# Own input buffers for the third and fourth group, one load stream, and new orders for the opening of a graph-and-experts kernel

## The chip, the cores and the metric

One NeuronCore of a Trainium2 chip runs the whole program. The time is the device time of one execution in microseconds (us); the smaller it is, the better. The engines are named as the profile names them: PE is TensorE (PEld its weight loads), DVE is VectorE, ACT is ScalarE, POOL is GpSimd, and SP is SyncE, which only issues transfers here. An engine name with a q behind it (SPq, ACTq, PEq) is that engine's instruction queue.

## The reference

There are 32 graphs of 256 nodes with 128 features each. A layer of graph aggregation is followed by a mixture of eight experts, of which the router picks two for each node (`_layernorm` is (x - mean) / sqrt(var + 1e-5), no scale):

```python
def _L0_gnn_ref(x, adj, eps, W1, b1, W2, b2):
    aggregated = jnp.einsum('bnm,bmd->bnd', adj, x)
    h = (1.0 + eps) * x + aggregated
    h = jax.nn.relu(h @ W1 + b1)
    return h @ W2 + b2
...
logits = tokens @ router_w.T
probs = jax.nn.softmax(logits, axis=-1)
rw, re = jax.lax.top_k(probs, TOP_K)                   # TOP_K = 2 of 8 experts
rw = rw / jnp.maximum(rw.sum(-1, keepdims=True), 1e-12)
...
for e in range(E):
    h = jax.nn.gelu(tokens @ w1[e] + b1[e], approximate=False)
    y = h @ w2[e] + b2[e]
    out = out + combine[:, e:e + 1] * y
...
x = x + _L0_gnn_ref(_layernorm(x), adj, ...)
x = x + _L0_ffn_ref(_layernorm(x), ...)
```

## The kernel before, in words

A group is two graphs, that is 512 tokens, 128 to a partition tile. There are 16 groups, and each passes through the same steps. Every engine has an instruction order written out by hand: an opening for groups 0 and 1 (and the first half of group 2), then `iteration(i)`, which carries four neighbouring groups at once (two iterations written out, a hardware loop, two more written out), then a tail. The engines meet only through semaphores, and each engine takes its instructions strictly in the written order.

The steps of a group n, with the names of functions and tiles:

- `load` (SP): `x_sb` (256 KB) and `adj_sb` (512 KB). Both have two slots, by the parity of the group, so group 2 waits until group 0 has been read by everyone.
- `ln1_stat` (DVE: four statistics, then four aggregations into `mv1`, which must wait until the group before has been normalised), `ln1_rstd` (POOL: `rs`, `nb`), `normalise` (ACT, but DVE for group 0: `xn`).
- `add_self` (POOL, but DVE for group 0): adds (1 + eps) times the identity (`diag`) to the adjacency. `add_bias` (POOL): `xb` = x + b2.
- `adj_transposes` (PE, two halves, into `bankT`), `adjT_copy` (ACT), `aggregate` (PE), `aT_copy` (ACT) and `a_low` (DVE), which split the result into a high and a low part.
- `ffn1` (PE, two halves of three passes), `hidden_relu` (ACT, `hT`), `ffn2` (PE), `first_residual` (DVE, `x1`).
- `ln2_stat` (DVE), `ln2_rstd` (POOL), `z_centre` and `z_scale` (DVE, `z`), `z_transposes` (PE, `bankA`), `z_high` (ACT), `z_low` (DVE), `residual` (POOL).
- `router` (PE), `logits`, `top_two`, `choose` (DVE), `gap_tanh` (ACT), `combine_weights` (DVE for group 0, else POOL), `weight_transpose` (PE), `c_whole_copy` (ACT). `write_row` and `read_rows` (SP) send the weights through DRAM and back into all partitions (`c_bc`). `cT_copy`, `write_lines` and `bias` serve the experts' bias.
- For each expert e: `up` (PE, `bankH`), `gelu` (ACT), `weigh` (DVE: times `c_bc`, into `gc`), `high` (ACT), `low` (DVE), `down` (PE, `bankY`). `yT_copy`, `output_transposes`, `output` and `store` end it.

`keep_busy(bank)` is a dummy product of `ident` with itself on PE; nothing reads it. `w1_sb` and `w2_sb` (512 KB each) are the experts' weights; ACT casts each to its high part and DVE subtracts. `W1_sb`, `W2_sb` (128 KB each) are the graph layer's. The bank `bankY` takes the aggregation, one hidden half and the result of group 1 in the opening.

```python
after(sp, xb_ready, n.count(1, -1))
after(sp, xn_ready, n.count(1, -1))
after(sp, adjT_ps, n.count(GG, -GG))
sp.dma_start(x_sb[:, n.parity], x_view).then_inc(x_in[n.parity], 16)
sp.dma_start(adj_sb[:, n.parity], adj_view).then_inc(adj_in[n.parity], 16)
```

Of the kernel before, what the change touches and what calls it, by code (L numbers as in the profile page):

```python
# [8 lines left out]
ALU = mybir.AluOpType  # L9
ACT = mybir.ActivationFunctionType  # L10
# [8 lines left out]
class Step:  # L19
# [11 lines left out]

    def index(self):
        return self.count(1, 0)
# [6 lines left out]
    def loads(self):  # L40

        fixed = 16 * (self.c // 2 + 1)
        return fixed if self.k is None else self.k * 16 + fixed


def gnn_moe_block(nc, x, adj, eps, W1, b1, W2, b2, router_w, w1, mb1, w2, mb2_rows, out):
# [23 lines left out]
    with ctx:  # L70
# [40 lines left out]
        x_sb = sb("x_sb", [P, 2, T, D])  # L111
        adj_sb = sb("adj_sb", [P, 2, T, N])
# [85 lines left out]
        x_in = [sem(f"x_in{j}") for j in range(2)]  # L198
        adj_in = [sem(f"adj_in{j}") for j in range(2)]
# [54 lines left out]
        CLEARED, CONSTS, DIAG, SETUPS, ROUTE_STEPS = 8, 11, 13, 7, 6  # L254
# [33 lines left out]
        def add_self(unit, eng, n):  # L288
# [3 lines left out]
            eng.wait_ge(adj_in[n.parity], n.loads())  # L292
            graphs = adj_sb[:, n.parity].rearrange("p (g c) m -> p g c m", g=GG)
# [7 lines left out]
        def _(sp):  # L301
# [11 lines left out]
            def load(n, x_view, adj_view):  # L313
# [7 lines left out]
                sp.dma_start(x_sb[:, n.parity], x_view).then_inc(x_in[n.parity], 16)  # L321
                sp.dma_start(adj_sb[:, n.parity], adj_view).then_inc(adj_in[n.parity], 16)
# [38 lines left out]

            sp.dma_start(adj_sb[:, 0], rows(group[0], adj_rows)).then_inc(adj_in[0], 16)
            sp.dma_start(eps1[:], eps.partition_broadcast(P)).then_inc(eps_landed, 16)
            sp.dma_start(x_sb[:, 1], rows(group[1], x_rows)).then_inc(x_in[1], 16)
            sp.wait_ge(adj_in[0], 16)
            sp.dma_start(adj_sb[:, 1], rows(group[1], adj_rows)).then_inc(adj_in[1], 16)
            sp.dma_start(w1_sb[:], w1.rearrange("e d f -> d e f")).then_inc(w1_landed, 16)
            sp.dma_start(W2_sb[:], W2.rearrange("(j p) d -> p j d", p=P)).then_inc(W2_landed, 16)
            sp.dma_start(w2_sb[:], w2.rearrange("e f d -> f e d")).then_inc(w2_landed, 16)
            load(group[2], rows(group[2], x_rows), rows(group[2], adj_rows))  # L370
            load(group[3], rows(group[3], x_rows), rows(group[3], adj_rows))
# [4 lines left out]
            write_lines(group[0])  # L376
            read_rows(group[0], 3)
            write_row(group[1])
            read_rows(group[1], 0)
# [53 lines left out]
        def _(pool):  # L433
# [19 lines left out]
            def add_bias(n):  # L453
# [4 lines left out]
                nc.gpsimd.tensor_tensor(xb[:], x_sb[:, n.parity],  # L458
# [70 lines left out]
            assert const.n == CONSTS  # L529
# [9 lines left out]
            ln1_rstd(group[1])  # L539
            add_self(nc.gpsimd, pool, group[2])  # L540
# [33 lines left out]
        def _(act):  # L574
# [17 lines left out]
            def normalise(n):  # L592
# [6 lines left out]
                for t in range(T):  # L599
                    last = nc.scalar.activation(xn[:, n.parity, t, :], x_sb[:, n.parity, t, :], ACT.Identity,  # L600
                                                bias=nb1[:, t:t + 1], scale=rs1[:, t:t + 1])
# [70 lines left out]
            act.dma_start(x_sb[:, 0], x_rows[:, 0:T, :]).then_inc(x_in[0], 16)  # L672
# [3 lines left out]
            act.dma_start(W1_sb[:], W1).then_inc(W1_landed, 16)  # L676
            act.dma_start(b2_bc[:], b2.partition_broadcast(P)).then_inc(b2_landed, 16)
# [19 lines left out]
            aT_copy(group[1])  # L697
            z_high(group[0])
            hidden_relu(group[1], 0)
# [830 lines left out]
```

## Time and profile before

| | |
|---|---|
| time before, median of 3 runs | 339.16 us (338.9 to 339.2) |
| the profiled execution, its own time | 338.15 us |
| its span, first to last instruction | 336.4 us |
| PE busy | 324.3 us (96%) |
| DVE busy | 290.8 us (86%) |
| ACT busy | 241.9 us (72%) |
| POOL busy | 182.3 us (54%) |
| mean granted clock of TensorE | 0.995 |
| DMA, mean over the span | 158 GB/s |

A busy share is time with an instruction in the engine. Matmuls overlap their neighbours, so the sum of their durations exceeds the time they take: the spacing of starts is the price of one. The 1.75 us between span and time lie around the program.

### The profile page before, as it was taken

The numbers are of one execution on the slowest core, as the hardware profiler recorded it, in microseconds if no ns is written. First come the engines' busy times: TensorE is split into PE (matmuls) and PEld (weight loads), VectorE is DVE, ScalarE is ACT, GpSimd is POOL, SyncE is SP. The second block draws the span as 40 slices with busy tenths as digits, with TensorE's granted clock in tenths as the row PEclk, the third lists the DMA queues.
The fourth block names the chain that finished last, engine by engine and source line by source line (L and its number), as shares of the span: only waits on it lengthen the run. The fifth ranks groups of instructions, "written<-read, shape, count | busy, mean of one in ns | idle before, by whom it ended". The sixth has DMA issues, their size and how long they took to land.

```text
span 336.4 us, 6813 instructions
## 1 busy us (share of the span) xinstructions
PE 324.3 (96%) x1725; PEld 267.7 (80%) x1725; DVE 290.8 (86%) x963; ACT 241.9 (72%) x471; POOL 182.3 (54%) x273
## 2 busy tenths in 40 slices
PE   6989699999999999999999999999999999999995
PEld 2667388888888888888888888888888888878785
DVE  2647688999999989899999989899999989979982
ACT  1264767878687877868787877868877887877740
POOL 5655449192846649192855739193855839172200
PEclk9999979999999999999999999999999999999999
DMA  6811524738174664628182563629183553517082
GB/s 207 240 36 61 189 70 117 236 86 298 36 247 136 191 194 123 228 84 286 45 282 98 173 202 117 240 66 296 53 266 117 186 174 84 193 35 252 12 293 58
DMA packets 39946, 53.04 MB, mean 158 GB/s; under 512 B 2506, under 2 KB 31732, under 8 KB 39924
## 3 DMA queue, kind: packets, MB, share of 16 engines
q1 hardware_dynamic: 39024, 52.31, 48.5%
q10 hardware_dynamic: 900, 0.48, 0.5%
q8 instruction: 9, 0.15, 0.2%
q14 instruction: 13, 0.11, 0.1%
HBM read 47.54 MB, written 4.46 MB: 155 GB/s over the span
## 4 chain that ended last, share of the span: by engine, by line
PE 84%; DVE 5%; DMA 4%; POOL 3%; issue 2%; ACT 1%; ACTq 0%; SPq 0%; DVEq 0%; POOLq 0%
PE bankY L1187 27%; PE bankH L1187 24%; PE bankB L1187 14%; PE bankA L1187 11%; PE bankT L1203 4%; PE bankA L1246 2%; PE bankO L1344 2%; DMA c_bc<-c_row 1%; DMA b_rows<-in_L_gnn_b 1%; DVE gc L987 1%; POOL rs L467 1%; POOL xb L458 1%; DMA c_row<-c_whole 1%; DVE gc_lo L995 1%; PE bankO L1276 1%
## 5 line engine op out<-in xcount | busy, mean ns | idle before, releaser
L651 ACT ACTIVATE g_sb<-bankH,mb1T 128x512 f32<-128x512 f32 x128 | 86.2, 685 | 27.3 <-PE bankH L1187 26.8
L987 DVE TENSOR_TENSOR gc<-g_sb,c_bc 128x512 f32<-128x512 f32 x128 | 86.8, 699 | 1.5 <-issue 1.2
L995 DVE TENSOR_TENSOR gc_lo<-gc,gc_hi 128x512 fp32r<-128x512 f32 x120 | 81.1, 695 | 2.3 <-ACT gc_hi L661 2.3
L661 ACT ACTIVATE gc_hi<-gc 128x512 fp32r<-128x512 f32 x120 | 72.4, 629 | 3.1 <-DVE gc L987 2.0
L1187 PE MATMUL bankH<-zT_hi,w_lo 128*128 128x512 f32 x128 | 55.2, 431 | 0.1
L490 POOL TENSOR_TENSOR gap<-top 128x4 f32<-128x4 f32 x14 | 2.9, 209 | 93.1 <-DVE top L930 93.1
L1187 PE MATMUL bankH<-zT_hi,w_hi 128*128 128x512 f32 x128 | 50.8, 397 | 0.0
L1187 PE MATMUL bankH<-zT_lo,w_hi 128*128 128x512 f32 x128 | 50.7, 396 | 0.0
L1187 PE MATMUL bankY<-gc_hi,w_lo 128*128 128x512 f32 x120 | 49.3, 411 | 0.0
L1187 PE MATMUL bankY<-gc_hi,w_hi 128*128 128x512 f32 x120 | 47.4, 395 | 0.0
L1187 PE MATMUL bankY<-gc_lo,w_hi 128*128 128x512 f32 x120 | 47.2, 393 | 0.0
L1187 PE MATMUL bankA<-adjT,xn 128*128 128x256 f32 x120 | 30.8, 402 | 0.0
L1187 PE MATMUL bankB<-W_sb,hT 128*128 128x128 f32 x240 | 29.3, 275 | 0.9 <-ACT hT L610 0.9
L1187 PEld LDWEIGHTS bankB<-W_sb,hT 128*128 128x128 f32 x240 | 28.1, 192 | 2.4 <-issue 1.3
L475 POOL TENSOR_TENSOR res<-x,z 128x512 f32<-128x512 f32 x16 | 24.7, 1545 | 8.8 <-DVE o_sb L1004 8.0
L1187 PEld LDWEIGHTS bankH<-zT_hi,w_hi 128*128 128x128 f32 x128 | 24.2, 189 | 5.7
L1187 PEld LDWEIGHTS bankH<-zT_hi,w_lo 128*128 128x128 f32 x128 | 24.3, 190 | 5.6 <-ACT g_sb L651 1.8
L1187 PEld LDWEIGHTS bankH<-zT_lo,w_hi 128*128 128x128 f32 x128 | 24.4, 190 | 3.6
L1187 PEld LDWEIGHTS bankY<-gc_hi,w_hi 128*128 128x128 f32 x120 | 22.5, 188 | 5.6
L1187 PEld LDWEIGHTS bankY<-gc_hi,w_lo 128*128 128x128 f32 x120 | 22.6, 189 | 4.6 <-DVE gc_lo L995 0.2
L1187 PEld LDWEIGHTS bankY<-gc_lo,w_hi 128*128 128x128 f32 x120 | 22.6, 188 | 4.6
L600 ACT ACTIVATE xn<-x_sb,nb,rs 128x128 f32<-128x128 f32 x60 | 24.7, 488 | 1.6 <-POOL nb L451 1.6
(149 smaller groups left out, 657.3 us busy)
## 6 DMA issues: line engine op xcount, KB each, us to landing
c_bc<-c_row SPq DMA_DIRECT2D x64, 512.0 KB, 5.5
adj_sb<-in_adj SPq DMA_DIRECT2D x16, 512.0 KB, 8.0
out<-o_sb SPq DMA_DIRECT2D x16, 256.0 KB, 2.3
x_sb<-in_x SPq DMA_DIRECT2D x15, 256.0 KB, 7.1
w_sb<-in_L_ffn_w SPq DMA_DIRECT2D x2, 512.0 KB, 6.0
c_lines<-cT SPq DMA_DIRECT2D x16, 48.0 KB
x_sb<-in_x ACTq DMA_DIRECT2D x1, 256.0 KB, 5.0
c_row<-c_whole SPq DMA_DIRECT2D x16, 16.0 KB, 1.4
```

The lines of the kernel that those rows point to most:

```text
L458: nc.gpsimd.tensor_tensor(xb[:], x_sb[:, n.parity], b2_bc[:].unsqueeze(1).to_broadcast([P, T, D]), ALU.add).then_inc(xb_ready, 1)
L467: nc.gpsimd.tensor_tensor(rs2[:], ve2[:], half[:], ALU.pow).then_inc(rs2_ready, 1)
L475: nc.gpsimd.tensor_tensor(res[:, n.parity], x1[:], z[:], ALU.add).then_inc(res_ready, 1)
L600: last = nc.scalar.activation(xn[:, n.parity, t, :], x_sb[:, n.parity, t, :], ACT.Identity, bias=nb1[:, t:t + 1], scale=rs1[:, t:t + 1])
L651: nc.scalar.activation(g_sb[:, e, :], bankH[e % 2][:], ACT.Gelu, bias=mb1T[:, e:e + 1]).then_inc(g_ready, 1)
L661: nc.scalar.activation(gc_hi[:, e % DEPTH, :], gc[:, e % DEPTH, :], ACT.Copy).then_inc(hi_ready, 1)
L987: nc.vector.tensor_tensor(gc[:, e % DEPTH, :], g_sb[:, e, :], c_bc[:, i.parity, e, :], ALU.mult).then_inc(gc_ready, 1)
L995: nc.vector.tensor_tensor(gc_lo[:, e % DEPTH, :], gc[:, e % DEPTH, :], gc_hi[:, e % DEPTH, :].bitcast(F32), ALU.subtract).then_inc(lo_read ...
L1187: return nc.tensor.matmul(out_ap, lhsT, rhs, start=start, stop=stop)
L1203: last = nc.tensor.transpose(bankT[g][:, c * N + r * P:c * N + (r + 1) * P], adj_sb[:, n.parity, g * NC + r, c * P:(c + 1) * P], ident[:])
L1246: last = nc.tensor.transpose(bankA[:, t * P:(t + 1) * P], z[:, t, :], ident[:])
L1344: last = nc.tensor.transpose(bankO[:, t * P:(t + 1) * P], yT[:, t * P:(t + 1) * P], ident[:])
```

## The change

`x_sb` and `adj_sb` get four slots and semaphores each instead of two. Groups 2 and 3 use slots 2 and 3 (a new property `slot`), all others their parity, as before. SP issues x of group 0 first, then its adjacency, and the transfers of groups 2 and 3 stand among those of the weights, with no wait but the one for group 0's adjacency. `eps` moves to ACT's queue, `W1_sb` and `b2_bc` from it. POOL clears three tiles later, behind the second group's statistics. The written orders of PE, ACT, DVE and POOL up to the first iteration are new, and four of the eight dummy products between them are gone. Outside the hardware loop `ln1_stat` also waits for the aggregation of the group before, which stands ahead of it on the same engine. Inside `iteration` and in the tail nothing moves.

```diff
+    @property
+    def slot(self):
+        return self.c if self.k is None and self.c in (2, 3) else self.parity
...
-        x_sb = sb("x_sb", [P, 2, T, D])
-        adj_sb = sb("adj_sb", [P, 2, T, N])
+        x_sb = sb("x_sb", [P, 4, T, D])
+        adj_sb = sb("adj_sb", [P, 4, T, N])
...
 POOL
-            const(nc.gpsimd.memset(lg[:], LOWEST))
-            const(nc.gpsimd.memset(c_lines[:].bitcast(F32), 0.0))
-            const(nc.gpsimd.memset(zeros[:].bitcast(F32), 0.0))
...
             ln1_rstd(group[0])
-            pool.wait_ge(b2_landed, 16)
-            add_bias(group[0])
             pool.wait_ge(self_added, NC)
             add_self(nc.gpsimd, pool, group[1])
             ln1_rstd(group[1])
+            const(nc.gpsimd.memset(lg[:], LOWEST))
+            const(nc.gpsimd.memset(c_lines[:].bitcast(F32), 0.0))
+            const(nc.gpsimd.memset(zeros[:].bitcast(F32), 0.0))
+            pool.wait_ge(b2_landed, 16)
+            add_bias(group[0])
             add_self(nc.gpsimd, pool, group[2])
             add_bias(group[1])
             ln2_rstd(group[0])
+            ln1_rstd(group[2])
             residual(group[0])
             add_self(nc.gpsimd, pool, group[3])
-            ln1_rstd(group[2])
...
 ACT
             normalise(group[1])
+            aT_copy(group[1])
+            adjT_copy(group[2], 0)
             act.wait_ge(w1_landed, 16)
             nc.scalar.activation(w1_hi[:], w1_sb[:], ACT.Copy).then_inc(w_high, 1)
+            hidden_relu(group[1], 0)
+            hidden_relu(group[1], 1)
+            z_high(group[0])
+            gelu(group[0], 0)
+            gelu(group[0], 1)
+            gelu(group[0], 2)
+            gap_tanh(group[0])
+            adjT_copy(group[2], 1)
+            gelu(group[0], 3)
             act.wait_ge(w2_landed, 16)
             nc.scalar.activation(w2_hi[:], w2_sb[:], ACT.Copy).then_inc(w_high, 1)
...
             z_high(group[1])
             normalise(group[2])
             gelu(group[0], 6)
+            cT_copy(group[0])
+            aT_copy(group[2])
+            gelu(group[0], 7)
...
 PE
             aggregate(group[0])
-            keep_busy(bankH[1])
...
             ffn2(group[0])
-            keep_busy(bankH[1])
             aggregate(group[1])
             adj_transposes(group[2], 0)
             keep_busy(bankH[1])
-            adj_transposes(group[2], 1)
-            keep_busy(bankH[1])
-            z_transposes(group[0])
             ffn1(group[1], 0)
             ffn1(group[1], 1)
+            z_transposes(group[0])
+            ffn2(group[1])
+            up(group[0], 0)
             router(group[0])
```

SP's opening before. The names are tile<-input; `w_sb` stands for both experts' weights, `W_sb` for the graph layer's.

```order
L362 DMA adj_sb<-in_adj 128x4x256
L363 DMA eps<-in_L_gnn_eps 128x1
L364 DMA x_sb<-in_x 128x4x128
L366 DMA adj_sb<-in_adj 128x4x256
L367 DMA w_sb<-in_L_ffn_w 128x8x128
L368 DMA W_sb<-in_L_gnn_W 128x2x128
L369 DMA w_sb<-in_L_ffn_w 128x8x128
L321 DMA x_sb<-in_x 128x4x128
L322 DMA adj_sb<-in_adj 128x4x256
```

SP's opening now.

```order
L369 DMA x_sb<-in_x 128x4x128
L370 DMA adj_sb<-in_adj 128x4x256
L371 DMA W_sb<-in_L_gnn_W 128x256
L372 DMA b_bc<-in_L_gnn_b 128x128
L373 DMA x_sb<-in_x 128x4x128
L375 DMA adj_sb<-in_adj 128x4x256
L376 DMA W_sb<-in_L_gnn_W 128x2x128
L377 DMA x_sb<-in_x 128x4x128
L378 DMA adj_sb<-in_adj 128x4x256
L379 DMA w_sb<-in_L_ffn_w 128x8x128
L380 DMA x_sb<-in_x 128x4x128
L381 DMA adj_sb<-in_adj 128x4x256
```

Group 0's x leads, and the pairs of groups 2 and 3 stand around `w1_sb`, ahead of `w2_sb`.

DVE before, from the second residual of the opening (group 1's) to the first two `weigh` of group 0: group 1's residual, statistics, the subtraction of `w2_sb`, then z, group 3's statistics and `z_low`.

```order
L863 TENSOR_TENSOR x<-bankY,xb 128x512
L872 BN_STATS st<-x 128x6 x4
L875 MEMSET wait_cell 128x2
L877 BN_AGGR mv<-st 128x2 x4
L1057 TENSOR_TENSOR w_lo<-w_sb,w_hi 128x1024
L893 TENSOR_TENSOR z<-x,mv 128x512
L901 TENSOR_TENSOR z<-z,rs 128x512
L829 BN_STATS st<-x_sb 128x6 x4
L834 MEMSET wait_cell 128x2
L836 BN_AGGR mv<-st 128x2 x4
L908 TENSOR_TENSOR zT_lo<-bankA,zT_hi 128x512
L987 TENSOR_TENSOR gc<-g_sb,c_bc 128x512 x2
```

DVE now, from the end of group 0's routing (its weights' low part) to the start of group 1's logits; group 1's residual and statistics stand ahead of that routing.

```order
L983 TENSOR_TENSOR c_parts<-c_parts 128x32
L904 TENSOR_TENSOR z<-x,mv 128x512
L912 TENSOR_TENSOR z<-z,rs 128x512
L840 BN_STATS st<-x_sb 128x6 x4
L845 MEMSET wait_cell 128x2
L847 BN_AGGR mv<-st 128x2 x4
L919 TENSOR_TENSOR zT_lo<-bankA,zT_hi 128x512
L1078 TENSOR_TENSOR w_lo<-w_sb,w_hi 128x1024
L930 COPY lg<-bankB 128x4x8
L932 TENSOR_TENSOR lg<-lg,bankB 128x4x8
```

The subtraction of `w2_sb` moved from ahead of group 1's z to behind its `z_low`; group 3's aggregation still stands ahead of `z_low`.

## Rows read from the trace of the kernel before

**Rows 1.** The page: busy tenths and granted clock in 40 slices.

```profile
PE   6989699999999999999999999999999999999995
PEclk9999979999999999999999999999999999999999
```

**Rows 2.** Busy time in four stretches: stretch, length, PE, PEld, DVE, ACT, POOL, clock, DMA.

```profile
40.00:50.00 10.00, 7.80 (x34) 6.47 (x35) 7.70 (x34) 6.46 (x14) 3.22 (x8) 0.83 0.27 97
50.00:60.00 10.00, 10.00 (x55) 8.24 (x53) 8.90 (x22) 8.19 (x18) 8.34 (x8) 1.00 0.45 138
60.00:80.00 20.00, 20.00 (x111) 16.89 (x111) 19.71 (x64) 15.94 (x33) 11.40 (x17) 1.00 0.61 187
140.00:260.00 120.00, 120.00 (x652) 101.94 (x651) 111.98 (x380) 95.69 (x189) 73.18 (x112) 1.00 0.51 163
```

**Rows 3.** Transfers issued at 0.73 us (two) and 12.31 us: KB, us to landing.

```profile
adj_sb<-in_adj SPq DMA_DIRECT2D x1, 512.0 KB, 4.6
x_sb<-in_x ACTq DMA_DIRECT2D x1, 256.0 KB, 5.0
...
x_sb<-in_x SPq DMA_DIRECT2D x1, 256.0 KB, 2.7
```

**Rows 4.** Timeline of the first 27 us: start, us, engine, work [idle before <-releaser].

```profile
2.79 0.52 POOL L527 MEMSET c_lines<- 128x512 f32 x1
6.42 0.62 POOL L532 TENSOR_SCALAR diag<-ident,eps 128x128 f32<-128x128 f32 x1
6.84 0.27 PE L1355 MATMUL bankO<-ident,rw_sb 8*128 8x8 f32 x1 [1.54 <-DMA b_rows<-in_L_gnn_b]
7.25 2.08 PE L1187 MATMUL bankH<-ident 128*128 128x512 f32 x2
20.14 1.04 ACT L694 ACTIVATE w_hi<-w_sb 128x1024 fp32r<-128x1024 f32 x1
20.70 1.02 PE L1187 MATMUL bankH<-ident 128*128 128x512 f32 x2
20.90 0.69 DVE L863 TENSOR_TENSOR x<-bankB,xb 128x512 f32<-128x512 f32 x1 [4.71 <-PE bankB L1187]
23.78 1.87 POOL L467 TENSOR_TENSOR rs<-ve,half 128x4 f32<-128x4 f32 x1
26.44 0.65 PE L1246 MATMUL bankA<-ident,z 128*128 128x128 f32 x4 [0.39 <-DVE z L901]
```

**Rows 5.** Group 0's `normalise`, by tile: duration ns min/median/max, first and last start.

```profile
L843 DVE TENSOR_SCALAR xn<-x_sb,nm,rs x4: 335/763/1192, 9.4 to 11.9; 128x128 f32<-128x128 f32 x4
```

**Rows 6.** The chain that ended last, in order of time: start, us, what.

```profile
31.08 1.80 PE bankY L1187 x16
...
39.65 2.56 issue
...
55.30 1.40 PE bankY L1187 x6
...
63.59 1.83 PE bankA L1187 x8
```

**Rows 7.** Timeline from 39 to 63 us, columns as in rows 4.

```profile
39.48 1.63 ACT L600 ACTIVATE xn<-x_sb,nb,rs 128x128 f32<-128x128 f32 x4
41.15 0.18 DVE L836 BATCH_NORM_AGGREGATE mv<-st 128x2 f32<-128x6 f32 x1 [2.14 <-issue]
42.20 0.25 PE L1187 MATMUL bankB<-rwT_parts,zT_hi 128*128 128x16 f32 x1 [2.56 <-issue]
50.45 0.40 PE L1187 MATMUL bankY<-gc_hi,w_lo 128*128 128x512 f32 x1
62.33 1.88 DVE L987 TENSOR_TENSOR gc<-g_sb,c_bc 128x512 f32<-128x512 f32 x3
62.64 0.17 PE L1187 MATMUL bankB<-rwT_parts,zT_hi 128*128 128x16 f32 x1
```

**Rows 8.** Stretches behind the wait of PE, columns as in rows 2.

```profile
44.00:45.00 1.00, 1.00 (x4) 0.73 (x4) 0.92 (x14) 0.70 (x2) 0.45 (x2) 0.50 0.00 0
45.00:46.00 1.00, 1.00 (x4) 0.82 (x3) 0.76 (x3) 0.00 (x0) 0.00 (x0) 0.50 0.19 45
47.00:48.00 1.00, 1.00 (x7) 0.83 (x6) 1.00 (x3) 0.64 (x1) 0.84 (x3) 0.83 0.89 279
```

More of the change, by code:

```diff
@@ L826, in ln1_stat @@
                     return
-                dve.wait_ge(x_in[n.parity], n.loads())
+                dve.wait_ge(x_in[n.slot], n.loads())
+                if n.k is None:
+                    after(dve, ln1_stats, n.count(1, 0))
                 for t in range(T):
-                    last = nc.vector.bn_stats(st1[:, t, :], x_sb[:, n.parity, t, :])
+                    last = nc.vector.bn_stats(st1[:, t, :], x_sb[:, n.slot, t, :])
                 last.then_inc(ln1_sub, 1)
@@ L1035, in _ @@
             normalise(group[0])
-            ln1_stat(group[1])
-            dve.wait_ge(W1_landed, 16)
-            split(W1_hi[:], W1_lo[:], W1_sb[:])
-            a_low(group[0])
-            first_residual(group[0])
-            ln2_stat(group[0])
-            z_centre(group[0])
-            dve.wait_ge(w_high, 1)
-            nc.vector.tensor_tensor(w1_lo[:], w1_sb[:], w1_hi[:].bitcast(F32), ALU.subtract).then_inc(w1_split, 1)
-            z_scale(group[0])
-            a_low(group[1])
-            z_low(group[0])
-            ln1_stat(group[2])
-            dve.wait_ge(pool_const, CONSTS)
-            logits(group[0])
-            top_two(group[0], True)
-            choose(group[0])
-            combine_weights(group[0])
-            first_residual(group[1])
-            ln2_stat(group[1])
-            dve.wait_ge(w_high, 2)
-            nc.vector.tensor_tensor(w2_lo[:], w2_sb[:], w2_hi[:].bitcast(F32), ALU.subtract).then_inc(w2_split, 1)
-            z_centre(group[1])
-            z_scale(group[1])
-            ln1_stat(group[3])
-            z_low(group[1])
-            weigh(group[0], 0)
-            weigh(group[0], 1)
-            logits(group[1])
-            top_two(group[1])
-            weigh(group[0], 2)
-            choose(group[1])
-            a_low(group[2])
-            low(group[0], 0)
-            weigh(group[0], 3)
-            low(group[0], 1)
             dve.wait_ge(b2_rows, 16 * (PARTS - 1))
@@ L1077, in _ @@
                                     ALU.subtract).then_inc(mb2_split, 1)
+            dve.wait_ge(W1_landed, 16)
+            split(W1_hi[:], W1_lo[:], W1_sb[:])
+            ln1_stat(group[1])
+            a_low(group[0])
+            ln1_stat(group[2])
+            first_residual(group[0])
+            ln2_stat(group[0])
+            a_low(group[1])
+            z_centre(group[0])
+            z_scale(group[0])
+            dve.wait_ge(w_high, 1)
+            nc.vector.tensor_tensor(w1_lo[:], w1_sb[:], w1_hi[:].bitcast(F32), ALU.subtract).then_inc(w1_split, 1)
+            z_low(group[0])
+            first_residual(group[1])
+            ln2_stat(group[1])
+            dve.wait_ge(pool_const, CONSTS)
+            logits(group[0])
+            top_two(group[0], True)
+            choose(group[0])
+            combine_weights(group[0])
+            z_centre(group[1])
+            z_scale(group[1])
+            ln1_stat(group[3])
+            z_low(group[1])
+            dve.wait_ge(w_high, 2)
+            nc.vector.tensor_tensor(w2_lo[:], w2_sb[:], w2_hi[:].bitcast(F32), ALU.subtract).then_inc(w2_split, 1)
+            logits(group[1])
+            top_two(group[1])
+            choose(group[1])
+            weigh(group[0], 0)
+            a_low(group[2])
+            weigh(group[0], 1)
+            weigh(group[0], 2)
+            low(group[0], 0)
+            weigh(group[0], 3)
+            low(group[0], 1)
             weigh(group[0], 4)
             low(group[0], 2)
+            weigh(group[0], 5)
+            first_residual(group[2])
             low(group[0], 3)
-            low(group[0], 4)
-            first_residual(group[2])
-            weigh(group[0], 5)
             ln2_stat(group[2])
             weigh(group[0], 6)
+            low(group[0], 4)
+            weigh(group[0], 7)
             z_centre(group[2])
             low(group[0], 5)
-            weigh(group[0], 7)
             z_scale(group[2])
@@ L1095, in _ @@
             weigh(group[1], 2)
+            low(group[1], 0)
+            logits(group[2])
             weigh(group[1], 3)
-            logits(group[2])
-            low(group[1], 0)
             def iteration(i):
@@ L1416, in _ @@
             up(group[1], 7)
+            bias(group[0])
             down(group[0], 6)
```

101 lines of the change are left out of this document (44 added, 57 removed).

## The prediction, made before the changed kernel was run

> **What bounds the kernel now.** I read the page first, for the engine that is never idle and for where it is idle after all; then the busy time by stretch, then the chain and the timeline of the first 63 us, then the transfers. The page shows PE at 9 or more tenths in nearly every slice, with gaps only in the first six slices and at the end [rows 1]. The stretches say it sharper: from 50 us on PE is busy for all of its time, 120.00 of 120.00 us in the middle, with DVE close behind at 111.98 [rows 2]. So the middle has the length of PE's work, and the change adds and removes nothing there. What an edit of the opening can give is one number: how much earlier PE starts the first iteration, that is `router` of group 2, at 62.5 us (its first product is drawn at 62.64, behind the load of its weights) [rows 7]. From there on the same work follows in the same order. So I work out that one start anew, from checkpoints of before.
>
> In the opening PE is held by others: it waits 1.54 us for the small weights, 0.39 us for `z` of group 0 [rows 4], and 2.56 us for the low half of z of group 1 [rows 6, 7]. That last wait has a clear cause. DVE stands in `ln1_stat` of group 3, whose aggregation may not overwrite `mv1` before ACT has normalised group 2 (39.48 to 41.1), so DVE idles 2.14 us, and `z_low` of group 1, on which `router` waits, stands behind it [rows 7]. Behind this wait PE's granted clock is 0.50 from about 44 to 47.4 us [rows 8], the lower of its two levels (1.2 instead of 2.4 GHz); these 3.4 us do the work of 1.7.
>
> **The change, checkpoint by checkpoint.** Prices are start-to-start spacings with the full clock: an `up`, a `down` or a half of `ffn1` 0.70 (two take 1.40), `aggregate` 1.83, `ffn2` 1.80 [rows 6]; a 128x512 operation of DVE 0.63 (three in 1.88) [rows 7]; a cast of expert weights 1.04 on ACT [rows 4].
>
> *Up to the first residual (before: 20.90).* x of group 0 shared the DMA engines with its adjacency and took 5.0 us; x alone took 2.7 [rows 3]. Put first it should land at about 3.4 instead of 5.7. `eps` and the small weights no longer stand behind 512 and 256 KB on their queues; a landing 2.5 to 4.5 us after issue puts `diag` at 4.3 instead of 7.04 and the small weights at about 5.2 instead of 6.8 [rows 3, 4]. The statistics of group 0 then end on POOL near 7.0. DVE adds the diagonal at 5.3 (the adjacency lands as before), does its five small set-up steps, and normalises group 0 from 7.2 to 8.6, not from 9.4 to 12.2. PE: two dummies end at 5.2, small transposes, dummy, eight transposes, dummy, all at the low level as before (a dummy took 2.08 us there, 1.02 later [rows 4]), and `aggregate` of group 0 from about 10.3 to 11.8 or 12.3. DVE has meanwhile mb2, the split of W1 and group 1's statistics, to about 12; `a_low` of group 0 ends at 13.2, `ffn1` at 14.6, the two relus at 15.7, `ffn2` at 17.7. First residual: 17.85, 3.05 us earlier. Its cover is DVE itself: both `a_low`'s input and DVE's queue are ready within 0.5 us of each other, so neither alone can give more. POOL's three fills (about 1 us, the long one 0.52 [rows 4]) and `add_bias` of group 0 now stand behind group 1's statistics (14.0), and end at 16.4: hidden by `ffn2` with 1.4 us to spare. The dummy removed behind `aggregate` lies in PE's wait for DVE and gives nothing.
>
> Here a rule bears on one row. The four operations of group 0's `normalise` took 335 to 1192 ns each, 2.8 us in all, while POOL ran `xb` and the diagonal of group 1 beside them [rows 5]. The Trainium skill, page "SBUF — State Buffer", section "Who interferes with whom", says that VectorE and GpSimd share a pair of ports as an exclusive lock, so that the later instruction is blocked for the whole of the other. By that rule the four take 4 x 0.335 = 1.4 us once POOL is idle; by the row's own sum they would take 2.8 again, and the first residual would come 0.4 us later than I say. I take the short one, since the shortest of the four is 335 ns.
>
> *To z of group 0 on PE (before: 26.44).* The dummy behind `ffn2` is gone (about 0.9) and `aggregate` of group 1 runs 17.7 to 19.6. DVE: residual 18.5, statistics 19.8, then `a_low` of group 1 at 20.4 to 21.1, which now stands ahead of `z_centre` (to 21.8). That costs nothing as POOL works on `rs` then: `add_bias` of group 1 to 19.9, `rs` at about 22.0 (1.87 before, beside DVE [rows 4]). z ends at 22.7, its transposes start at 22.85: 3.6 us earlier.
>
> *To z of group 1 on PE (before: 38.29).* `ffn1` of group 1 runs 21.2 to 22.6, the relus wait for the cast of w1 (to 22.0; w1 itself should land near 14) and end at 23.4, `ffn2` runs 23.5 to 25.4 and not 31.08 to 32.9 [rows 6]. In exchange `up` 0 starts at 25.4, `router` of group 0 at 26.1, not 28.6. Group 1's residual and statistics then lie on DVE in the time in which it would wait for that router. Routing of group 0: logits 27.6, top two 28.1 to 29.5, weights ready at 30.7 (the tanh behind three gelus is at 29.4, not late). z of group 1 by DVE at 30.7 to 32.1; POOL's `rs` for it is ready near 30. Start of its transposes: 32.1, 6.2 us earlier.
>
> *To the start of group 1's router (before: 42.20).* ACT: fourth gelu 30.7, cast of w2 31.7, row of weights copied 31.9 (one cast later than it could be), two gelus 33.2, `z_high` 33.8, `normalise` of group 2 to 35.4. The stall is still there, since the order on both engines is the same: DVE aggregates at 35.45, `z_low` ends at 36.65. Router: 36.7, 5.5 us earlier; PE, with two `up` left, idles 2.8 us instead of 2.56.
>
> *To the first down (before: 50.45).* With the full clock: router to 37.6, `aggregate` of group 2 to 39.4. DVE: subtraction of w2 (1.2) to 37.9, logits, top two, choose 39.8, `weigh` 40.4, `a_low` of group 2 at 41.0. `ffn1`, `up`, `ffn1` to 43.15; two `weigh` and `low` to 42.8. First `down`: 43.2, 7.3 us earlier. The broadcast of group 0's weights, issued from 33.4 on, is there by 38 to 41 and is not late.
>
> *To the first iteration (before: 62.5).* PE has from there 7 more `down`, the first, and 6 `up` at 0.70, `ffn2` 1.80, transposes 0.55 and the bias 0.23: 12.5 us, to 55.7. DVE has 17 operations at 0.63 and 1.3 of statistics, 12.0 us from 42.8 to 54.8: 0.9 us of slack. Start: 55.7, 6.8 us earlier with the clock at the full level throughout. But the wait of 2.8 us is as long as the one behind which the clock fell, and little work of size lies about it, so I assume the same fall again: 3.4 us at 0.50, 1.7 us lost in `aggregate` of group 2 and what follows, of which PE recovers nothing. Start: 57.4.
>
> Sum: 62.5 - 57.4 = 5.1 us. On the profiled execution's own 338.15 that gives 333.05; the median of the runs shown is 1.0 us above it, so 334.1.
>
> **The rivals.** Changes within 0.2% (0.7 us) can't be told from none here.
>
> (A, forecast, 0.62) 331.8 to 335.8 about 334.1. The low end is the case without the fall of the clock (332.3) and 0.5 us less on the first checkpoints; the high end adds the 0.4 of the normalise and 1.3 of small waits that my spacings leave out (DVE idled 2.3 of 10 us between 40 and 50 [rows 2], and I allow it nearly nothing there).
>
> (B, half of it comes, 0.20) 335.8 to 338.4, at 336.8. Each engine is now packed, and one late hand-over gives back 2 to 3 us. The likeliest is the broadcast for group 1: its row is copied on ACT near 46.9, written, and read from 49.5; at some 4 us to landing it is there at 53.5, when DVE wants its first `weigh` at about 53.3. By the same count it was some 2.6 us early before. If the reads take 6 us (beside two more of them and a load of 768 KB) DVE is held 2.2 us and PE 1.3, and with the fall of the clock and the small waits this is 336.8. Against it: DMA is idle from 41 on.
>
> (C, slower, 0.12) 341. PE's clock. Four of the dummies go, and between 12 and 32 us PE has waits of 0.6, 1.1, 0.7 and 0.3 us. If they leave the clock at 0.50 there, each microsecond of it costs half of one on the path; from 12 to 28 us that is 8 us, of which about 1 lies under waits: 334.1 + 7 = 341. It decides from 10 us at the low level on, where the gain of 5.1 is gone. For it: the dummies stand exactly at PE's waits, and one wait of 2.56 us was enough for a fall [rows 7, 8]. Against it: the wait of 0.39 us at 26 us brought no fall before [rows 4], and the early stretch is now more dense, not less. The Trainium skill, page "TensorE: Matmul & The Clock Gate", Part 1, says that the clock is throttled by default and that only sustained activity releases it; the trace agrees in the dummies of 2.08 and 1.02 us [rows 4].
>
> (D, no change, 0.06) The transfers of groups 2 and 3 were never late before: x of group 2 lands at 15.0, and nothing above waited for it. If the new orders give nothing either, since the stall of 2.56 us (kept) absorbs every earlier start, the time is 339.
>
> **How the numbers follow.** The forecast is A's. Range: A and B without B's last microsecond, 331.8 to 337.4, hold 0.62 + 0.17, near 8 in 10. Faster is A and B, 0.82; same D, 0.06; slower C, 0.12.
>
> **What would show it.** Right: first residual near 17.9, z of group 0 on PE near 22.9, of group 1 near 32, a PE wait of about 2.8 us up to 36.7, first `down` near 43 to 45, first iteration near 57.4, and PE busy without a break from then on. Wrong: a granted clock of 0.50 for several microseconds before 32 us; PE waiting inside the first iteration; `a_low` of group 2 or `weigh` of group 1 waiting for a transfer; x of group 0 landing at 5 us still.

## The result, and the profile after

The changed kernel takes 335.6 us (median of 4 runs, 334.77 to 336.45) against 339.12 us for the kernel before: a ratio of 0.9887, interval 0.9856 to 0.9918. In a later set of runs on one chip it took 335.54 us, ratio 0.9859 (0.9828 to 0.9890). It is 3.5 us faster, where 5.1 were forecast, and 1.5 us above the predicted 334.1. The profiled execution took 336.45 us with a span of 334.7, the slowest of its four, so it shows only 1.7 us against the 338.15 of before.

The page after, busy tenths of PE and its granted clock in 40 slices of 8.4 us, to be held against [rows 1].

```profile
PE   5989799999999999999999999999999999999995
PEclk9999779999999999999999999999999999999999
```

The clock now has two slices at 7 instead of one. The same four stretches as in [rows 2], same columns:

```profile
40.00:50.00 10.00, 9.82 (x39) 7.60 (x39) 8.13 (x28) 6.21 (x12) 5.06 (x8) 0.74 0.23 93
50.00:60.00 10.00, 9.19 (x46) 7.33 (x45) 9.96 (x24) 8.03 (x18) 5.68 (x8) 1.00 0.73 229
60.00:80.00 20.00, 20.00 (x111) 16.98 (x110) 19.04 (x62) 15.61 (x31) 11.62 (x17) 1.00 0.57 189
140.00:260.00 120.00, 120.00 (x654) 101.96 (x653) 112.47 (x376) 95.30 (x190) 74.43 (x111) 1.00 0.51 163
```

The middle is as before, PE 120.00 of 120.00 us. The difference between the two profiled executions is the start of the first iteration, `router` of group 2: 1.9 us earlier, for a time 1.7 us shorter. The checkpoints in the timeline of the changed kernel (start, us, engine, work, idle before), which answer to [rows 4, 7]:

```profile
7.16 0.27 PE L1366 MATMUL bankO<-ident,rw_sb 8*128 8x8 f32 x1 [1.85 <-DMA b_rows<-in_L_gnn_b]
12.09 1.97 PE L1198 MATMUL bankA<-adjT,xn 128*128 128x256 f32 x8
20.11 0.69 DVE L874 TENSOR_TENSOR x<-bankB,xb 128x512 f32<-128x512 f32 x1 [0.25 <-PE bankB L1198]
24.79 0.60 PE L1257 MATMUL bankA<-ident,z 128*128 128x128 f32 x4
34.14 0.66 PE L1257 MATMUL bankA<-ident,z 128*128 128x128 f32 x4
37.24 0.17 DVE L847 BATCH_NORM_AGGREGATE mv<-st 128x2 f32<-128x6 f32 x1 [2.38 <-issue]
38.29 0.25 PE L1198 MATMUL bankB<-rwT_parts,zT_hi 128*128 128x16 f32 x1 [1.97 <-issue]
39.86 3.76 PE L1198 MATMUL bankA<-adjT,xn 128*128 128x256 f32 x8
47.33 0.40 PE L1198 MATMUL bankY<-gc_hi,w_lo 128*128 128x512 f32 x1
55.08 0.50 PE L1198 MATMUL bankH<-zT_hi,w_lo 128*128 128x512 f32 x1 [0.81 <-ACT g_sb L662]
60.75 0.17 PE L1198 MATMUL bankB<-rwT_parts,zT_hi 128*128 128x16 f32 x1
```

| checkpoint | before | forecast | after |
|---|---|---|---|
| first residual | 20.90 | 17.85 | 20.11 |
| z of group 0 on PE | 26.44 | 22.85 | 24.79 |
| z of group 1 on PE | 38.29 | 32.1 | 34.14 |
| router of group 1 | 42.20 | 36.7 | 38.29 |
| first `down` | 50.45 | 43.2 (full clock) | 47.33 |
| first iteration (first product) | 62.64 | 57.4 | 60.75 |

Two parts give less than forecast: the first, to the first residual (0.8 us gained instead of 3.05), and the way behind group 1's router, where the lead shrinks from 3.9 to 1.9 us. Of these 2.0 us, 0.8 go between that router and the first `down` and 1.2 from there to the first iteration. Between the first residual and the router the new orders gain 3.1 us against 2.5 forecast.

**The first step.** The first transfers of the changed kernel: those issued at 0.74 us, then the adjacency at 1.23 us (KB, us to landing), which answer to [rows 3].

```profile
x_sb<-in_x SPq DMA_DIRECT2D x1, 256.0 KB, 4.9
eps<-in_L_gnn_eps ACTq DMA_DIRECT2D x1, 0.5 KB, 4.6
...
adj_sb<-in_adj SPq DMA_DIRECT2D x1, 512.0 KB, 5.9
```

x, first in its queue, lands at 5.65 us, no earlier than before (5.7), and the adjacency at 7.1 instead of before 5.4, when SP issued the next. The small weights let PE go at 7.16 instead of 6.84, though x was no longer ahead of them. The traffic shows how: rate in 40 slices of the first 10 us (0.25 us each), before the change:

```profile
GB/s 0 0 0 0 0 0 0 86 225 322 123 35 100 289 367 383 375 359 314 164 112 279 350 352 371 328 254 190 180 238 283 324 338 338 311 320 340 332 328 299
```

And with the change:

```profile
GB/s 0 0 0 0 0 0 0 102 176 96 39 17 51 90 100 117 148 201 254 344 377 371 381 371 373 342 322 299 268 158 49 23 33 106 205 283 373 381 369 356
```

Nothing moves before 1.75 us, both kernels fall near 2.9 us (to 35 GB/s before, to 17 with the change), and the changed one climbs back slowly: 148 GB/s at 4 us against 375.

**Behind the router.** Granted clock in four stretches of the changed kernel, columns as in [rows 8].

```profile
38.00:38.50 0.50, 0.21 (x2) 0.24 (x2) 0.50 (x2) 0.00 (x0) 0.00 (x0) 0.94 0.98 328
39.00:40.00 1.00, 1.00 (x6) 1.00 (x6) 0.33 (x1) 0.00 (x0) 0.00 (x0) 0.50 1.00 389
44.00:45.00 1.00, 0.91 (x3) 0.18 (x1) 0.71 (x2) 1.00 (x4) 0.00 (x0) 0.50 0.00 0
45.00:46.00 1.00, 0.91 (x4) 0.81 (x5) 1.00 (x2) 1.00 (x3) 0.85 (x2) 0.87 0.00 0
```

The clock stands at 0.50 from 38.4 to about 45.2 us, 6.8 us where it was 3.4 before the change. Group 2's aggregation takes 3.2 us between starts (39.86 to 43.06) instead of the 1.83 of [rows 6]. That is the loss of 0.8 us up to the first `down`. The 1.2 us behind it are not the clock's: from the first `down` to the first iteration the profiles with all the new orders take 13.4 to 13.5 us, whether the clock fell (`e1_x_on_act`) or not (`e5_dummies`, `e8_w2_first`), against 12.2 before. In all of them but `e2_stat_late`, whose low clock lies in this stretch, PE waits 0.75 to 0.92 us there for a gelu.

### The profile page after: what moved, and what is told of

It reads as the page before. It is cut to its first block and busy times, and to the rows that moved or that the text cites. A ratio compares the mean times of both kernels' runs of the same rounds, so it can differ in the third digit from the quotient of the medians.

```text
span 334.7 us, 6802 instructions
## 1 busy us (share of the span) xinstructions
PE 321.4 (96%) x1717; PEld 267.4 (80%) x1717; DVE 290.0 (87%) x963; ACT 241.1 (72%) x471; POOL 179.6 (54%) x273
## 5 line engine op out<-in xcount | busy, mean ns | idle before, releaser
L1006 DVE TENSOR_TENSOR gc_lo<-gc,gc_hi 128x512 fp32r<-128x512 f32 x120 | 82.4, 706 | 1.9 <-ACT gc_hi L672 1.9
```

What stands on the lines that cost most here:

```text
L1006: nc.vector.tensor_tensor(gc_lo[:, e % DEPTH, :], gc[:, e % DEPTH, :], gc_hi[:, e % DEPTH, :].bitcast(F32), ALU.subtract).then_inc(lo_read ...
```

## The experiments

All ratios are to the kernel before, on the chip of the same set. `e1_x_on_act`, `e2_stat_late`, `e3_stream_only` and `e4_orders_only` ran on one chip, `e5_dummies`, `e6_after`, `e8_w2_first` and `e9_old_first` on another, the other three on a third. The kernel before took 339.54, 340.20 and 339.30 us on them, so across chips the ratios are to be compared and not the times.

**Half of the change each.** In `e3_stream_only` the slots, semaphores and transfers of the change stand in the kernel before:

```diff
-        x_sb = sb("x_sb", [P, 2, T, D])
+        x_sb = sb("x_sb", [P, 4, T, D])
...
-            sp.dma_start(adj_sb[:, 0], rows(group[0], adj_rows)).then_inc(adj_in[0], 16)
+            sp.dma_start(x_sb[:, 0], rows(group[0], x_rows)).then_inc(x_in[0], 16)
+            sp.dma_start(adj_sb[:, 0], rows(group[0], adj_rows)).then_inc(adj_in[0], 16)
...
-            load(group[2], rows(group[2], x_rows), rows(group[2], adj_rows))
-            load(group[3], rows(group[3], x_rows), rows(group[3], adj_rows))
```

> The kernel before with the buffers, semaphores and the transfers of the change (four slots, one stream, x first, eps on ACT's queue), but with the old orders of PE, ACT, DVE and POOL. If the loads bring nothing by themselves: 338.9 to 339.4, as before; if the slow start of the single queue costs, 339.5 to 340.5; if the loads are what counts, 336 to 337.

Measured: 338.73 us, 0.9961 (0.9935 to 0.9986). In its profile PE again waits 2.56 us ahead of group 1's router, the clock behind it stands at 0.50 for 6.8 us, and the first iteration starts at 62.67 (62.64 before the change). `e4_orders_only` is the reverse: the changed kernel with those lines as before.

> The changed kernel's orders of PE, ACT, DVE and POOL with the old two slots and the old transfers (groups 2 and 3 load when groups 0 and 1 have been read). If the orders need the early loads: POOL stands in add_self of group 2 until its adjacency lands near 21 us, z of group 0 comes 1 to 2 us later than in the changed kernel, and the time is 336.5 to 340. If the buffers are not needed: 335 to 335.6, or less, since the old first transfers are quicker.

Measured: 338.31 us, 0.9958 (0.9935 to 0.9981). Each half gives 0.4%, the two together 1.1 to 1.4% (0.9887 and 0.9859 in the two sets). That they give more together than the sum of the halves is likely and not beyond the noise: two halves of 0.4% multiply to 0.992, whose own interval is about 0.3% to either side. The timeline of `e4_orders_only` shows what the orders need the loads for:

```profile
18.23 0.37 SPq L326 DMA_DIRECT2D x_sb<-in_x  x1
18.64 0.51 SPq L327 DMA_DIRECT2D adj_sb<-in_adj  x1
20.87 0.87 DVE L836 BATCH_NORM_STATS2 st<-x_sb 128x6 f32<-128x128 f32 x4 [5.88 <-DMA x_sb<-in_x]
22.17 0.66 DVE L870 TENSOR_TENSOR x<-bankB,xb 128x512 f32<-128x512 f32 x1
22.49 1.41 POOL L301 TENSOR_TENSOR adj_sb<-adj_sb,diag 128x256 f32<-128x256 f32 x2 [4.29 <-DMA adj_sb<-in_adj]
```

The new DVE order has group 2's statistics ahead of the first residual, so a late x of group 2 holds the residual up to 22.17, 2 us later than in the changed kernel, and POOL stands 4.3 us. The place was not the one I had expected (POOL alone), the direction was. PE then waits 2.56 us for that adjacency (at 23.95), with a fall of the clock of 3.4 us behind it. Rival D, that early loads change nothing, is half true: alone they gave 0.4%, and the new orders rest on them.

**The first transfers.** `e1_x_on_act`:

```diff
-            sp.dma_start(x_sb[:, 0], rows(group[0], x_rows)).then_inc(x_in[0], 16)
...
+            act.dma_start(x_sb[:, 0], x_rows[:, 0:T, :]).then_inc(x_in[0], 16)
             act.dma_start(eps1[:], eps.partition_broadcast(P)).then_inc(eps_landed, 16)
```

> The changed kernel with one edit: group 0's x is again the first transfer of ACT's queue (eps behind it), so SP's queue opens with the adjacency. Theory Q (the first transfers are slow because nearly all bytes stand in one queue): the adjacency lands by 5.4 us as before the change instead of 7.15, PE's first aggregation ends 1 to 1.5 us earlier, and the time falls by 0.7 to 1.5 us against the changed kernel (335.6), to about 334.5. Rival R (the slow start is the chip's own, whatever the queue): adjacency at 7 us again, time within 0.4 us of the changed kernel's.

Measured: 336.63 us, 0.9899 (0.9865 to 0.9933) against 0.9887 and 0.9859 for the changed kernel: no gain. `e9_old_first` puts all first transfers back, W1 and b2 at the end of ACT's queue, and keeps the rest of the stream:

```diff
             sp.dma_start(adj_sb[:, 0], rows(group[0], adj_rows)).then_inc(adj_in[0], 16)
-            sp.dma_start(W1_sb[:], W1).then_inc(W1_landed, 16)
-            sp.dma_start(b2_bc[:], b2.partition_broadcast(P)).then_inc(b2_landed, 16)
+            sp.dma_start(eps1[:], eps.partition_broadcast(P)).then_inc(eps_landed, 16)
```

> The changed kernel with the first transfers as they were before the change (adjacency, eps and group 1's x on SP's queue; x, the small weights, W1 and b2 on ACT's, W1 and b2 last), and the rest of the stream as changed. Theory M (W1 and b2 between the adjacency and the next x delay the adjacency, since transfers issued close together land close together): adjacency at 5.4 instead of 7.15 us, group 1's adjacency near 9.6 instead of 10.6, first residual at 19.0 to 19.5 instead of 20.1, time 0.5 to 1 us below the changed kernel's. Rival N (PE and DVE there wait for the small weights and eps, whose landing is the same): no difference.

Measured: 335.67 us, 0.9869 (0.9833 to 0.9905), the changed kernel's own (335.54). Yet the adjacency did land earlier, as SP's next issue shows (it waits for that landing; 7.14 in the changed kernel):

```profile
5.45 0.37 SPq L373 DMA_DIRECT2D adj_sb<-in_adj  x1
9.47 2.05 DVE L854 TENSOR_SCALAR xn<-x_sb,nm,rs 128x128 f32<-128x128 f32 x4 [0.70 <-POOL nb L460]
9.78 1.40 POOL L303 TENSOR_TENSOR adj_sb<-adj_sb,diag 128x256 f32<-128x256 f32 x2 [0.43 <-DMA adj_sb<-in_adj]
```

In `e1_x_on_act` that issue is at 5.64. So a landing 1.5 to 1.7 us sooner is had either way, and bought nothing measurable. x landed at 5.8 (`e9_old_first`) and 5.9 us (`e1_x_on_act`), the small weights were there at 7.0 and 7.5, and PE's chain starts from those. The other two lines show a second reason: with its adjacency there sooner, POOL adds the diagonal of group 1 from 9.8 us on, beside group 0's `normalise`, which takes 2.05 us here and 1.85 in `e1_x_on_act`, against 1.12 in the changed kernel, where POOL starts at 10.74. So the aggregation, at 11.57 and 12.17, could not have started before 11.52 and 11.90, where `normalise` ended. First residual: 19.73 and 20.13. Rival N holds for the time; theories Q and M are right on the adjacency's landing and wrong on the time. The Trainium skill, page "Trainium Kernel Development and Optimization", section "Key Constraints", says that transfers from all queues run on the same 16 engines, so that issuing from several engines at once saves issue time alone. The time agrees (335.67 against 335.54); the landing does not: with x moved to the second queue alone, the adjacency, issued 0.5 us sooner, landed 1.5 us sooner.

**The clock in the first 13 us.** In its profiled execution `e8_w2_first` (below) had group 0's aggregation at 10.23, the seven others with the same code of PE ahead of it at 11.57 to 12.81. The rows, first of the changed kernel:

```profile
7.40 0.24 PE L1368 MATMUL bankO<-ident,b_rows 2*128 2x2 f32 x1
7.57 2.08 PE L1198 MATMUL bankH<-ident 128*128 128x512 f32 x2
9.44 1.87 PE L1214 MATMUL bankT<-ident,adj_sb 128*128 128x128 f32 x8
```

Then of `e8_w2_first`:

```profile
7.27 0.20 PE L1368 MATMUL bankO<-ident,b_rows 2*128 2x2 f32 x1
7.40 1.12 PE L1198 MATMUL bankH<-ident 128*128 128x512 f32 x2
8.36 1.04 PE L1214 MATMUL bankT<-ident,adj_sb 128*128 128x128 f32 x8
10.23 1.97 PE L1198 MATMUL bankA<-adjT,xn 128*128 128x256 f32 x8
```

Same work, half the time. `e2_stat_late`, `e6_after`, `e9_old_first` and `e1_x_on_act` began at the full level and fell back within 2 us. PE had idled 1.8 to 2.5 us ahead of the small weights in all of them. `e11_four` fills that wait:

```diff
             pe.wait_ge(pool_const, 2)
             keep_busy(bankH[1])
             keep_busy(bankH[1])
+            keep_busy(bankH[1])
+            keep_busy(bankH[1])
```

> The changed kernel with four instead of two dummy products at the start and nothing else. Theory E: group 0's aggregation at 10.3, first residual near 18.3 instead of 20.1, and against the changed kernel (335.5) 1 to 2 us less, 333.5 to 334.5. Rival G (the later fall of the clock, behind PE's wait for group 1's z, takes it back): first residual earlier, first iteration not, time 335 to 335.6. Rival F (dummies in the way): 335.5 to 336.5.

Measured: 333.93 us, 0.9828 (0.9786 to 0.9871), against 0.9859 (0.9828 to 0.9890) for the changed kernel. The dummies ended late, and the clock was full behind them:

```profile
1.54 6.64 PE L1198 MATMUL bankH<-ident 128*128 128x512 f32 x8 [1.54 <-POOL ident L528]
8.11 0.22 PE L1368 MATMUL bankO<-ident,rw_sb 8*128 8x8 f32 x1
8.38 1.12 PE L1198 MATMUL bankH<-ident 128*128 128x512 f32 x2
11.21 1.97 PE L1198 MATMUL bankA<-adjT,xn 128*128 128x256 f32 x8
```

First residual 19.26, where theory E had 18.3. The four dummies ran at the low level (6.64 us) and let the small transposes start at 8.11, 0.6 to 1.0 us behind the profiles with two and the same queues, so rival F, dummies in the way, holds in part. The intervals of the two ratios overlap, so alone this gain (about 1 us) is likely and not shown. The six runs spread over 3.1 us (332.26 to 335.37), no less than those of `e6_after` (2.6), and in order of their mean granted clock: 332.3 and 332.6 at 0.999 and 0.998, 333.2 and 334.7 at 0.995 and 0.993, 335.0 and 335.4 at 0.990. In the profile the fall behind group 1's router is still there.

**The stall behind z of group 1.** `e2_stat_late`:

```diff
-            ln1_stat(group[3])
             z_low(group[1])
+            ln1_stat(group[3])
             dve.wait_ge(w_high, 2)
```

> The changed kernel with group 3's first statistics on DVE moved from ahead of z_low of group 1 to behind it. Theory S (the stall is DVE waiting for ACT's normalise of group 2, and the clock falls because of it): PE's wait ahead of group 1's router shrinks from 2.0 us to under 0.5, the granted clock stays at full level or falls for 3.4 us at most, and the first iteration starts 2 to 5 us earlier: 331 to 333.5. Rival T (the wait is absorbed later by DVE, which is nearly full up to the first iteration): router earlier by 1.5 us, first iteration earlier by less than 1 us, time 335.

Measured: 332.23 us, 0.9765 (0.9727 to 0.9804): 1% below the changed kernel, whose interval (0.9828 to 0.9890) lies above. In the timeline PE's wait is gone, and the next one shows:

```profile
36.40 0.25 PE L1198 MATMUL bankB<-rwT_parts,zT_hi 128*128 128x16 f32 x1 [0.18 <-issue]
...
41.94 0.47 PE L1198 MATMUL bankB<-aT_hi,W_lo 128*128 128x512 f32 x1 [1.98 <-issue]
```

That is `ffn1` of group 2, waiting for `a_low` behind w2's subtraction and the routing on DVE. Behind this wait the clock fell for 3.4 us. `e8_w2_first` moves the subtraction (1.2 us) into DVE's wait ahead of `z_low`:

```diff
-            ln1_stat(group[3])
-            z_low(group[1])
             dve.wait_ge(w_high, 2)
             nc.vector.tensor_tensor(w2_lo[:], w2_sb[:], w2_hi[:].bitcast(F32), ALU.subtract).then_inc(w2_split, 1)
+            z_low(group[1])
+            ln1_stat(group[3])
```

> The changed kernel with two moves on DVE: the subtraction of w2 goes ahead of z_low of group 1, into the 1.6 us in which DVE waits for ACT's high part, and group 3's first statistics go behind z_low. With the statistics moved alone (332.2) PE still waited 1.98 us at 40 us for a_low of group 2, which stood behind the subtraction and the routing. If that wait is the queue on DVE: it shrinks to under 0.8 us, the clock no longer falls, and the time is 330 to 331.5. If DVE was not what it waited for: as with the statistics alone, 332.

Measured: 332.71 us, 0.9787 (0.9751 to 0.9822). The wait did shrink and the clock did stay:

```profile
34.73 0.25 PE L1198 MATMUL bankB<-rwT_parts,zT_hi 128*128 128x16 f32 x1 [0.16 <-issue]
35.62 1.97 PE L1198 MATMUL bankA<-adjT,xn 128*128 128x256 f32 x8
39.13 0.47 PE L1198 MATMUL bankB<-aT_hi,W_lo 128*128 128x512 f32 x1 [0.85 <-ACT aT_hi L601]
```

But no gain over `e2_stat_late` can be measured, where 330 to 331.5 had been expected; that the runs (331.02 to 333.66) spread over the two early clocks fits, and is not shown, as one run has a profile.

`e12_before_late` makes the first of these moves in the kernel before.

> The kernel before with one line moved: group 3's first statistics on DVE behind z_low of group 1. It prices the stall in the old order, where PE waited 2.56 us and the clock then stood at 0.50 for 3.4 us. If the stall and the clock behind it cost there what they cost in the changed kernel (3 to 4 us): 335.5 to 337. If old DVE order hides it: 338.5 to 339.5.

Measured: 338.39 us, 0.9971 (0.9936 to 1.0007), not told from no change. Router of group 1 came at 40.66 instead of 42.20, the first iteration at 62.63 instead of 62.64. In the old order PE lost it again later (8.78 us busy of 10 between 50 and 60 us), above all here:

```profile
51.22 0.33 PE L1276 MATMUL bankO<-ident,c_parts 128*128 128x128 f32 x1 [2.06 <-POOL c_parts L511]
```

The same stall is worth 1% in the new orders and 0.3% in the old, at most 0.6% by the interval.

**The clock behind the stall.** `e5_dummies`, with `e6_after`, the changed kernel once more, in the same set:

```diff
             up(group[0], 7)
+            pe.wait_ge(lg_ready, 1)
+            keep_busy(bankB)
+            keep_busy(bankB)
             router(group[1])
```

> The changed kernel with two dummy products on PE ahead of group 1's router, in the wait of 2.0 us there (each lasts 0.86 us at the full clock; bank B is free then). Theory K (the fall of the clock behind this wait costs): the granted clock stays at the full level from 36 to 46 us, the router starts no later than 38.4, the aggregation of group 2 takes 1.8 instead of 3.2 us, and the time falls by 1 to 2.5 us to 333.5 to 335. Rival L (DVE sets the pace up to the first iteration, the clock is hidden): time within 0.5 us of the changed kernel's.

> The changed kernel itself once more, as the baseline of this set of runs and for the spread of its times. Expected 335 to 337. If its spread (334.8 to 336.5 so far) comes from how long the clock stays low behind PE's wait of 2 us (3.4 us in one execution, 6.8 in another), this profile shows one of these two lengths, and the first iteration starts at about 60.0 or 60.8.

Measured: `e6_after` 335.54 us, 0.9859 (0.9828 to 0.9890); `e5_dummies` 333.64 us, 0.9803 (0.9767 to 0.9840), 1.9 us apart. The profile of `e6_after` again has the clock at 0.50 from 38.6 to 45.4 and the first iteration at 60.76. With the dummies the stall remains, filled, and the clock does not fall:

```profile
37.24 1.88 PE L1198 MATMUL bankB<-ident 128*128 128x512 f32 x4
39.37 0.25 PE L1198 MATMUL bankB<-rwT_parts,zT_hi 128*128 128x16 f32 x1 [0.25 <-issue]
40.25 1.97 PE L1198 MATMUL bankA<-adjT,xn 128*128 128x256 f32 x8
```

This execution was 1 us behind `e6_after` at the first residual (21.20 against 20.20, the early clock) and 1.3 us ahead at the first iteration (59.42). So the fall of the clock cost about 2 us, theory K; DVE does not hide it. Two kernels without an edit at this place point the same way, though the mean clock of a run counts an early fall too: the one run of `e9_old_first` with a mean granted clock of 1.000 took 333.80 us, its five others, at 0.988 to 0.990, 335.5 to 336.5, and the one run of `e6_after` at 0.999 took 334.38, its five others 334.9 to 337.0. In the profiles of `e1_x_on_act` and `e9_old_first` the clock was low for 3.4 us only, with a wait of the same length, and their first iterations came at 59.97 and 59.46.

**The best version.** `e10_w2_first_four` joins the two moves on DVE with the four dummies.

> The changed kernel with the two moves on DVE (subtraction of w2 ahead of z_low of group 1, group 3's statistics behind it: 332.7, spread 331.0 to 333.7) and with four instead of two dummy products on PE at the start, in the wait for the small weights (5.3 to 7.2 us). Theory E (the spread is the clock's: with PE idle for 1.9 us there, it stands at one level or the other in the next 6 us): the 8x8 transposes take 0.20 us, aggregation of group 0 starts by 10.3 instead of 11.6 to 12.8, the time is 331.0 to 331.6 with a spread under 1 us. Rival F (the dummies run at the low clock, end at 8.7 and hold the small transposes up): aggregation at 12 or later, time 333.

Measured: 330.97 us (330.29 to 331.57), 0.9746 (0.9711 to 0.9780). It is the fastest, and the spread is 1.3 us where that of `e8_w2_first` was 2.6. The fastest runs of `e8_w2_first` (331.0) were as fast, so it looks as if the dummies do not speed up the good case and make it the usual one. That is not shown: the intervals of the two ratios overlap, they ran on different chips, `e11_four` with the same dummies spread over 3.1 us, and `e1_x_on_act` without them over 1.1. The small transposes took 0.20 us and the aggregation started at 10.54, 0.2 us later than theory E's 10.3.

## Why the prediction was right, and where it was not

**What bounds the kernel**: right. PE is busy for 20.00 of 20.00 us from 60 to 80 and for 120.00 of 120.00 from 140 to 260 in both kernels, and the time follows the start of the first iteration.

**The first residual**: wrong, and the largest miss. The step that failed is "Put first it should land at about 3.4 instead of 5.7", with `eps` and the small weights "2.5 to 4.5 us after issue". I priced the first transfer of the program by one at 12.31 us that had the engines to itself [rows 3]. Measured: x 4.9 us, `eps` 4.6, and the last of the small weights, issued at 2.21, usable at 7.16, 2 us later than the 5.2 forecast. PE's chain passes that delay on: `aggregate` of group 0 at 12.09 instead of 10.3. The order of the queue moved the adjacency (5.4, 5.6 or 7.1 us). x moved by a few tenths where 2.3 us were forecast: it was there at 5.2 to 5.7 us in the eight profiles in which it leads SP's queue, at 5.7 to 5.9 in the five in which it is on ACT's. The time did not move at all (`e1_x_on_act`, `e9_old_first`). The term was 3.05 us and measured 0.8. Why the early rate dips and climbs slower in the new order stays open, and no run issued the small weights first.

**"All at the low level as before"**: a choice between two levels that I did not know to be open. The level in the first 13 us differs between executions of the same stretch of code; it moves group 0's aggregation by up to 2.6 us (10.23 to 12.81). With the wait filled it was the full level in both profiles; with two dummies it stayed full in two of the others (`e8_w2_first`, `e3_stream_only`).

**The short `normalise`**: right. By tile, duration ns min/median/max in the changed kernel, to be held against [rows 5]:

```profile
L854 DVE TENSOR_SCALAR xn<-x_sb,nm,rs x4: 339/340/347, 9.3 to 10.1; 128x128 f32<-128x128 f32 x4
```

With POOL idle all four take 340 ns. POOL is idle there because its next adjacency comes late; where it came sooner (`e1_x_on_act`, `e9_old_first`) the four took 1.85 and 2.05 us again. The Trainium skill, page "SBUF — State Buffer", section "Who interferes with whom", says that a VectorE instruction with two inputs in SBUF contends with a GpSimd instruction that reads SBUF. The trace agrees in the subtraction of W1: 0.43 us before the change, it took 0.84 beside the diagonal of group 1.

```profile
10.74 1.77 POOL L303 TENSOR_TENSOR adj_sb<-adj_sb,diag 128x256 f32<-128x256 f32 x2 [1.57 <-DMA adj_sb<-in_adj]
11.09 0.84 DVE L1035 TENSOR_TENSOR W_lo<-W_sb,W_hi 128x256 fp32r<-128x256 f32 x1
```

**From the first residual to the router**: right in cause, and somewhat more than forecast. 3.1 us against 2.5, the largest part between the two z, where group 1's second layer and statistics stand ahead of group 0's routing.

**The stall stays**: right, 1.97 us of PE (2.8 forecast), with DVE's 2.38 us of waiting ahead of `z_low` as its cause: the move of one line removes it.

**"The same fall again: 3.4 us"**: the mechanism was right, the size wrong in the profiled execution (6.8 us) and right in the profiles of `e1_x_on_act` and `e9_old_first`. Holding the clock was worth 1.9 us.

**To the first iteration**: 13.4 us from the first `down`, where I had 12.5 (the terms I listed add up to 12.4); of this PE waited 0.81 us for a gelu (at 55.08), which stood on ACT behind `normalise` of group 3 and that behind POOL. This step failed as well: it counts only what "PE has from there" and DVE's slack, and puts nothing for a wait on ACT or POOL.

**The sum, and what of it was luck**: at the first iteration the forecast lead was 5.2 us and the profile shows 1.9. The way to the first residual lost 2.3 of the difference, the longer fall of the clock 0.8, the last stretch 0.9, and the steps between won 0.7. That execution was the slowest of four; by the medians 3.5 of 5.1 us came. So the time came into A's range although its largest term was missed, and although one of the signs of being wrong was there ("x of group 0 landing at 5 us still": it landed at 5.65, 4.9 us after issue). The upper end held 0.4 us for the `normalise`, which were not needed, and 1.3 for small waits, of which the gelu's took 0.9; it held nothing for the first transfers. That it was wide enough is in part luck.

**The rivals**: A held, at its edge: 335.6 lies 0.2 us below its upper end of 335.8. B's mechanism did not occur: no `weigh` waited for a broadcast. C occurred in part, as a longer fall, but not at the removed dummies: no fall showed between 14 and 36 us in the two profiles of the changed kernel, and `e3_stream_only`, which keeps all the dummies, had the fall of 6.8 us as well. D is refuted by the ratio.

## What to carry to other kernels

Follow the checkpoints of the engine that bounds, and price the first transfers of a program only by the first transfers of a program. Early loads and a new order can be worth little apart (0.4% each) and more together (1.1 to 1.4%): the new order waited 4 to 6 us for the loads it was written for, and the loads alone left the next wait of PE where it was. Where PE waits 2 us for one line on another engine, look first at what stands ahead of that line (1% here); where the wait can't be removed, dummy products in it can hold the clock (1.9 us here). A transfer that lands sooner also starts another engine sooner, and what that engine then runs beside has to be looked at.

## What the runs showed of the hardware that I had not expected

The first 256 KB of x landed 4.4 to 5.2 us after issue in all profiles, on either queue; the same transfer at 12.31 us took 2.7. Both kernels' traffic dips to 17 to 35 GB/s near 2.9 us.

In both kernels the profile's granted clock reads 1.00 in the first 13 us although the dummy took 2.08 us there and 1.02 later, so in that stretch the durations have to be read, not the clock row: 0.24 or 0.20 us for the 2x2 transpose, 2.08 or 1.12 for the dummy. An execution that began at the full level and fell back is recorded (0.93 over the first 10 us in `e1_x_on_act`). The Trainium skill, page "TensorE: Matmul & The Clock Gate", Part 1, says that the throttled level is the default and activity releases it; the trace agrees, in that the first two dummies took 3.78 us, at the low level, and in both profiles with two more of them the next dummy took 1.12 us, at the full one.

Behind a PE wait of 2 to 2.6 us the clock stood at the low level for 3.4 us in six profiled executions (before, `e1_x_on_act`, `e2_stat_late`, `e4_orders_only` at 24.5, `e9_old_first`, `e11_four`) and for 6.8 us in three (the changed kernel, `e6_after`, `e3_stream_only`). Twice it did not fall at all, behind 2.06 us in `e12_before_late` (above) and behind the router's wait in `e4_orders_only`:

```profile
41.81 0.25 PE L1194 MATMUL bankB<-rwT_parts,zT_hi 128*128 128x16 f32 x1 [1.98 <-issue]
```

Its aggregation behind it takes 1.97 us, as at the full level. So a wait of this length can cost a fall and need not, and what decides it these runs do not show.
